# Copies of x into the later blocks issued by SyncE, spread over the groups, in a graph layer with residual and norm

### What does this kernel compute?

```python
def reference(x, src, dst, W1, b1, W2, b2):      # x (50000, 512) float32; src, dst (25000,), sorted by dst
    agg = jax.ops.segment_sum(x[src], dst, num_segments=50000)
    h = x + agg
    y = jax.nn.relu(h @ W1 + b1) @ W2 + b2
    return layernorm(x + y)                      # eps 1e-5, over the 512 columns
```

### What was edited?

SyncE issues the copies of blocks 1 to 6, at the head of its step for group c. The list for a step comes from `due_at`: all 10 pieces of block 1 and the first 8 of block 2's 20 go before the first loads of h_block, the other 12 of block 2 at steps 0 and 1, and the last pieces of blocks 3, 4, 5 and 6 at steps 8, 20, 33 and 50. There is one semaphore for each block, and GpSimd waits for it ahead of the block's first column. A branch for edge lists in another order, which does not run on this input, is adapted to it and left out here.

```diff
--- before.py
+++ after.py
@@ -63,13 +63,23 @@
+    columns_beside_group = 4
+    due_at = [-1, -1] + [sum(groups_in[:s]) - cols_of[s] / columns_beside_group - 2 for s in range(2, n_blocks)]
...
-    n_copy_sems = 4
     n_nbr = 4
+    def pieces_at(c):
+        at = []
+        for s in range(1, n_blocks):
+            n = len(pieces_of(s))
+            at += [(s, q) for q in range(n) if floor(due_at[s - 1] + (due_at[s] - due_at[s - 1]) * q / n) == c]
+        return at
...
-        first_copied = sem("first_copied")
-        copied = sems("copied", n_copy_sems)
+        copied = sems("copied", n_blocks)
...
-            eng.dma_start(*rows).then_inc(semaphore, 16)
+            eng.dma_start(*rows).then_inc(copied[s], 16)
...
             for q in range(len(pieces_of(0))):
-                copy_piece(sp, 0, q, first_copied)
+                copy_piece(sp, 0, q)
...
-            for load in (load_x, load_h):
-                for c in range(2):
-                    for i in range(TPG):
-                        load(c, i)
+            def copy_pieces(c):
+                for s, q in pieces_at(c):
+                    copy_piece(sp, s, q)
+
+            for c in range(2):
+                for i in range(TPG):
+                    load_x(c, i)
+            copy_pieces(-1)
+            for c in range(2):
+                for i in range(TPG):
+                    load_h(c, i)
             for c in range(-1, last):
+                if c >= 0:
+                    copy_pieces(c)
                 for i in range(TPG):
                     load_h(c + 3, i)
...
-            def copies_beside(j):
-
-                s = block_of(j)
-                if s + 1 < n_blocks:
-                    done, n = j - col_at[s], len(pieces_of(s + 1))
-                    for at in range(pieces_to(s) + n * done // cols_of[s], pieces_to(s) + n * (done + 1) // cols_of[s]):
-                        wait(pool, copied[at % n_copy_sems], 16 * (at // n_copy_sems))
-                        copy_piece(pool, *pieces[at], copied[at % n_copy_sems])
-
-            def copies_landed(s):
-                for r in range(n_copy_sems):
-                    wait(pool, copied[r], 16 * len(range(r, pieces_to(s), n_copy_sems)))
+            def copy_landed(s):
+                pool.wait_ge(copied[s], 16 * len(pieces_of(s)))
...
             for j in range(n_first):
...
                 gather(j + n_nbr - 1)
-                copies_beside(j)
...
                 for j in range(n_first, n_cols):
                     if j == col_at[block_of(j)]:
-                        copies_landed(block_of(j))
+                        copy_landed(block_of(j))
                     pool.wait_ge(summed, 16 * j)
                     scatter(j)
                     if j + n_nbr - 1 < n_cols:
                         gather(j + n_nbr - 1)
-                    copies_beside(j)
```

More of the change, by code:

```diff
@@ L233, in load_block, with copy_piece @@
                               ).then_inc(semaphore, 16)
-        def copy_piece(eng, s, q, semaphore):
+        def copy_piece(eng, s, q):
             lo, hi = pieces_of(s)[q]
@@ L303, in scatter @@
                                         nbr[j % n_nbr][0:n, :], None, compute_op=ALU.add).then_inc(summed, 16)
-            pieces = [(s, q) for s in range(1, n_blocks) for q in range(len(pieces_of(s)))]
-            def pieces_to(s):
-                return sum(len(pieces_of(t)) for t in range(1, s + 1))
-            def copies_beside(j):
-                s = block_of(j)
-                if s + 1 < n_blocks:
-                    done, n = j - col_at[s], len(pieces_of(s + 1))
-                    for at in range(pieces_to(s) + n * done // cols_of[s], pieces_to(s) + n * (done + 1) // cols_of[s]):
-                        wait(pool, copied[at % n_copy_sems], 16 * (at // n_copy_sems))
-                        copy_piece(pool, *pieces[at], copied[at % n_copy_sems])
-            def copies_landed(s):
-                for r in range(n_copy_sems):
-                    wait(pool, copied[r], 16 * len(range(r, pieces_to(s), n_copy_sems)))
+            def copy_landed(s):
+                pool.wait_ge(copied[s], 16 * len(pieces_of(s)))
             n_first = cols_of[0]
@@ L327, in _ @@
             pool.wait_ge(rows_known, 1)
-            pool.wait_ge(first_copied, 16 * len(pieces_of(0)))
+            copy_landed(0)
             for j in range(n_first):
@@ L340, in add_one_by_one @@
                 pool.wait_ge(summed, 16 * n_first)
-                copies_landed(1)
                 for b in range(n_nbr):
@@ L373, in add_one_by_one @@
                 for s in range(n_blocks):
+                    copy_landed(s)
                     for lo in range(low_at[s], top_at[s], 16 * P):
@@ L379, in add_one_by_one @@
                         pool.wait_ge(one_moved, moved)
-                pool.inc_swdge_sem([summed], [16 * (n_cols - n_first)], mode="add")
-                pool.sem_inc(order_known, 1)
+                    if s == 0:
+                        pool.sem_inc(order_known, 1)
+                    else:
+                        pool.inc_swdge_sem([summed], [16 * cols_of[s]], mode="add")
             def add_columns():
```

### Where does the old version spend its time?

One profiled execution on the slowest core, in us unless ns is written; L12 is line 12 of the kernel. 1 busy time (PEld: TensorE's weight loads), 2 busy tenths in 40 slices (PEclk: granted clock), 3 DMA queues, 4 the chain that ended last, 5 costly groups with the idle time before them and its releaser, 6 DMA issues.

```text
span 2483.4 us, 36576 instructions
## 1 busy us (share of the span) xinstructions
PE 2371.0 (95%) x10962; PEld 1923.5 (77%) x10962; DVE 1472.1 (59%) x3192; ACT 1104.6 (44%) x1961; POOL 942.2 (38%) x851
## 2 busy tenths in 40 slices
PE   0398999999999999999999999999999999999999
PEld 0287888888888888888888888888888888888887
DVE  2155666666666666666666666666666666666665
ACT  1143444444444444444444444444444444444444
POOL 4555554555444444444455555555554000000000
PEclk9699999999999999999999999999999999999999
DMA  9999999999989889899766666666665444444432
GB/s 286 279 344 331 345 345 332 321 337 338 327 237 234 225 227 226 225 227 232 199 162 168 168 165 163 168 168 162 165 168 159 127 135 131 127 131 133 129 110 79
DMA packets 237820, 529.91 MB, mean 213 GB/s; under 512 B 40164, under 2 KB 40660, under 8 KB 234652
## 3 DMA queue, kind: packets, MB, share of 16 engines
q0 software_dynamic: 64688, 216.43, 34.2%
q1 hardware_dynamic: 114752, 210.20, 27.3%
q10 hardware_dynamic: 58348, 102.96, 12.1%
HBM read 368.55 MB, written 263.16 MB: 254 GB/s over the span
## 4 chain that ended last, share of the span: by engine, by line
PE 95%; DMA 4%; issue 1%; POOL 0%; SPq 0%; DVE 0%; ACT 0%; POOLq 0%; DVEq 0%
PE bank L633 44%; PE bank L620 44%; PE bank L608 7%; DMA h_block<-nbr,row_in 3%; DMA h_block<-in_x_dram 1%; DMA h_rows<-h_block 0%; SPq L240 0%; POOL h_block L302 0%; POOL nbr L294 0%; POOL h_block L240 0%; ACT o_mem L459 0%; SPq L232 0%; DVE bn_parts L579 0%; DVE y_mem L576 0%; ACT std L452 0%
## 5 line engine op out<-in xcount | busy, mean ns | idle before, releaser
L302 POOL DMA_INDIRECT h_block<-nbr,row_in x327 | 509.4, 1558 | 864.0 <-DMA h_block<-nbr,row_in 801.2
L620 PE MATMUL bank<-ht_hi,w_hi 128*128 128x512 f32 x1568 | 653.1, 417 | 0.6 <-DVE ht_lo L550 0.6
L633 PE MATMUL bank<-w_hi,r_hi 128*128 128x512 f32 x1564 | 620.2, 397 | 7.4 <-issue 7.4
L620 PE MATMUL bank<-ht_lo,w_hi 128*128 128x512 f32 x1568 | 621.6, 396 | 0.0
L633 PE MATMUL bank<-w_lo,r_hi 128*128 128x512 f32 x1564 | 619.6, 396 | 0.0
L633 PE MATMUL bank<-w_hi,r_lo 128*128 128x512 f32 x1564 | 619.2, 396 | 0.0
L620 PE MATMUL bank<-ht_hi,w_lo 128*128 128x512 f32 x1568 | 618.5, 394 | 0.0
L550 DVE TENSOR_TENSOR ht_lo<-bank,ht_hi 128x512 fp32r<-128x512 f32 x391 | 270.5, 692 | 520.1 <-ACT ht_hi L436 520.1
L436 ACT CAST ht_hi<-bank 128x512 fp32r<-128x512 f32 x391 | 229.5, 587 | 698.9 <-PE bank L608 698.9
L444 ACT ACTIVATE relu_f<-bank,b_col 128x512 f32<-128x512 f32 x392 | 269.5, 688 | 606.4 <-PE bank L620 605.7
L294 POOL DMA_INDIRECT nbr<-in_x_dram,edge_src x327 | 331.4, 1013 | 102.2 <-issue 99.3
(11 more groups left out here) (42 smaller groups left out, 1227.2 us busy)
## 6 DMA issues: line engine op xcount, KB each, us to landing
x_rows<-in_x_dram SPq DMA_DIRECT2D x391, 256.0 KB, 4.0
h_rows<-h_block SPq DMA_DIRECT2D x391, 256.0 KB, 2.9
out_dram<-o_mem ACTq DMA_DIRECT2D x390, 256.0 KB, 3.8
h_block<-in_x_dram POOLq DMA_DIRECT2D x190, 512.0 KB, 7.3
nbr<-in_x_dram,edge_src POOLq DMA_INDIRECT x327, 4.5
h_block<-nbr,row_in POOLq DMA_INDIRECT x327, 5.2
h_block<-in_x_dram SPq DMA_DIRECT2D x5, 512.0 KB, 6.8
y_mem<-in_L_gnn_W_dram SPq DMA_DIRECT2D x1, 1024.0 KB, 13.3
```

What stands on the lines that cost most here:

```text
L302: pool.indirect_dma_start(h_dram[s], bass.IndirectOffsetOnAxis(ap=row_in[0:n, j:j + 1], axis=0), nbr[j % n_nbr][0:n, :], None, compute_op= ...
L620: ins = nc.tensor.matmul(l1_ps[f % 2][:, 0:n], w[:, k, f * P:(f + 1) * P], h[:, k, 0:n], start=(t == 0 and k == 0), stop=(t == 2 and k == ...
L633: ins = nc.tensor.matmul(l2_ps[i % 2][:], r[:, k, i * P:(i + 1) * P], w[:, k, :], start=(t == 0 and k == 0), stop=(t == 2 and k == kb_n - 1))
```

### How fast was the old version?

| what | before |
|---|---|
| time, median of three runs | 2487.51 us |
| the profiled execution's own time | 2485.04 us |
| its span | 2483.4 us |
| TensorE matmul busy | 2371.0 us (95%) |
| VectorE busy | 1472.1 us (59%) |
| ScalarE busy | 1104.6 us (44%) |
| GpSimd busy | 942.2 us (38%) |
| GpSimd's DMA queue, share of the 16 engines | 34.2% |
| SyncE's DMA queue, share of the 16 engines | 27.3% |
| chain that ended last, by engine | PE 95%, DMA 4%, issue 1% |
| TensorE waiting for h_rows | 46.0 us in 3 waits, longest 40.0 us |

### What was predicted before the run?

TensorE, busy 95% of the span, was taken as the bound: 2487.5 us less 14 (start, net of block 2), plus 4 (block 4) and 2 (block 5), gives about 2479 us, range 2461 to 2499.

### Faster or slower?

Slower: a run takes 2.6% more time than it did.

The changed kernel took 2552.51 us (median of four runs, 2550.2 to 2556.27) where the kernel before took 2487.15 us beside it: a ratio of 1.0264, interval 1.0246 to 1.0281. It is 65 us slower, far above the range of the prediction.

What follows compares the result with a forecast made beforehand.

Steps and rivals of the forecast that it cites:

- That TensorE is the bound and only its idle time can move: Whole kernel: TensorE is busy for 95% of the span, so the change can move only its waits.
- Start, 18 us earlier: Block 1's eight columns take 42 us and begin perhaps 2 us earlier; second stretch of products starts some 18 us earlier.
- Given back at block 2, 3 to 4 us: At block 2's sums, TensorE's 7.44 us wait stays or grows by 3 to 4 us, leaving about 14 of 18 us.
- Block 4, 4 us: At block 4, 258 us for 39 columns allow 6.6 us each; columns expected at about 6.7, so 4 us lost.
- Block 5, 2 us: At block 5, columns have 6.0 us each and need 6.0, so 2 us lost.
- The way to slower, 2498 us: Columns stay at 7.2 us, blocks 2 and 4 stall 12 and 20 us more: 2498 us; slower by over 0.2%: 0.23.
- The budget in groups: Later blocks: time between TensorE groups, about 24.2 us each, divided by columns; block 4 gets 6.6 us a column, block 5 6.0.

### Why was the prediction wrong?

The cause of the loss: the change ties the last copy of each block to a TensorE group that comes too late. GpSimd then stands idle, 314 us in all against 52 before, and the sums of blocks 2, 3 and 4 are finished after SyncE needs them. SyncE waits in order, with x loads behind it, and TensorE stalls 24.1, 7.75 and 34.1 us, 66.0 us in place of 7.4. Putting the same late beginnings into the kernel before, with GpSimd still issuing every copy, gave 2549 us and stalls of 72.0 us; moving the last copies of blocks 3, 4 and 5 earlier by 2, 4 and 5 steps in the changed kernel gave 2511 us and left one stall, of 34.9 us at block 2; with block 2's copies also issued earlier, beside block 1's columns, it was 2499 us, 10.8 us above the kernel before. Leaving the schedule as it was and taking the x loads out from behind SyncE's wait gave 2513 us.

- **That TensorE is the bound and only its idle time can move** held: 58.6 us more of stalls, 0.9 us at the start and 6.5 us of matmul time make the 66.0 us between the spans. The 6.5 us were not in the sum. They go with TensorE's clock after a stall: the granted clock was 0.50 (1.2 of 2.4 GHz) from 921 to 927 us, right behind the 34 us of idling, and 0.99 in the 33 us after, and the first twelve products took 5.46 us in place of 2.8. In the whole execution 21.8 us of matmul time ran at 0.50, where it was 8.4 us before; the 13.4 us more would have taken half at full clock, which makes 6.7 us (an estimate).

The windows of the changed kernel around the end of that stall (stretch, its length, busy us of each engine, PEclk, DMA share, GB/s):

```profile
900.00:921.00 21.00, 0.00 (x0) 0.00 (x0) 0.78 (x3) 0.00 (x0) 7.72 (x6) 0.50 0.64 141
921.00:927.00 6.00, 5.10 (x12) 4.04 (x13) 4.33 (x10) 2.38 (x4) 0.00 (x0) 0.50 1.11 414
927.00:960.00 33.00, 33.00 (x154) 26.76 (x153) 19.90 (x42) 15.33 (x27) 0.00 (x0) 0.99 0.88 297
```

- **Start, 18 us earlier: failed.** The eight columns of block 1 did become cheaper (5.9 us in place of 7.1) and the load of h_rows behind them came in 2.7 us, not 7.6. But I had them begin 2 us earlier, and they began 14.6 us later. Eighteen copies of 512 KB went out from 22.6 us on, took 18.6 us each to land (median), and shared the DMA engines with the first block's scatters, which took 11.4 us each in place of 7.5, and with dst_after, which held back the flag that every load of h_block waits for: 68.8 us in place of 52. The first block's last scatter landed at 67.7 us, so either of the two alone would have held block 1 back about as long. With only 10 copies there the flag came at 55.4 us and the second stretch 3 us earlier, but the stalls behind it grew and the time was 2557 us.
- **Given back at block 2, 3 to 4 us: mis-sized.** The forecast had the stall through SyncE's wait stay at 7.4 us or grow by 3 to 4, because block 2's last copies go out only after block 1's sums. The mechanism was right, down to the stall through SyncE's waiting x loads. Its first scatter came 28.8 us behind block 1, not 22, and each column took 7.0 us, not 6.3. The stall was 24.1 us, 16.7 more than before.
- **Block 3: left out.** I took its sums to be in time and gave it no term; its last copy went out at 316.8 us, in step 8, its columns began at 324 us, and it stalled TensorE by 7.75 us.
- **Block 4, 4 us: the largest miss.** I worked out that 258 us were there for 39 columns, 6.6 us each, and that a column beside copies had taken 7.2. That budget was right: TensorE stopped 262 us after block 4's first scatter. Then I let the columns run at about 6.7 "in a queue of their own", which nothing measured supported. They took 7.5, and the stall was 34.1 us. The trace of before showed the DMA engines full while block 4 was summed (330 GB/s, a share of 1.01), and with SyncE issuing the copies they were as full (313 GB/s, 0.99) as long as copies ran. Nor was it GpSimd's queue that made columns slow beside copies: they took 8.2 us each beside SyncE's copies, five or six at a time, and 7.25 beside GpSimd's, one or two at a time. Only the last eight, with no copies beside them, took 5.1. The Trainium skill (DMA: Bandwidth & Descriptors, "Issuing engines are not separate DMA queues") says that DMAs issued from SyncE, ScalarE and GpSimd run on the same 16 engines and interleave. This case agrees as far as it goes: a queue of their own made the columns no faster, 7.5 us where they had taken 7.25. With the late beginning alone, put into the kernel before, the stall at this block was 24.3 us; about 10 us of the 34.1 go with the slower columns.
- **Block 5, 2 us:** it had the time that was worked out, its columns took 6.0 us, and it did not stall.
- **The way to slower, 2498 us** (full DMA engines, columns still at 7.2 us beside copies), came nearest to what happened, and was too cheap: it priced blocks 2 and 4 at 12 and 20 us more where they cost 16.7 and 34.1, kept the gain at the start and had nothing for block 3. Its own terms, 12 and 20 less 18 for the start, give 2501.5 us.

The budget in groups was the useful part of the argument and should have decided it. At blocks 2, 4 and 5 it came out with no slack or less, and at blocks 2 and 4 it was settled by a pace that nothing had measured. A stall is never won back, while slack that is left over is worth nothing, so errors of the pace do not cancel.

### What carries over to other kernels?

When work is moved from an engine that paces itself (copies beside its own columns) to one that keeps another engine's pace (a step for each group of TensorE), work out for each hand-over the time between the last input and the need, divide it by the steps, and compare that with the pace measured under the same DMA load; where it does not fit at the measured pace, it stalls. Leave slack there, and start early: here moving the last copies by a few steps was worth 41 us and cost no byte. And where an in-order issuer waits for a late event, look at what stands behind the wait: loads that have nothing to do with it held TensorE for more than half of these stalls.

### What did the runs show of the hardware that was not expected?

- Bursts from one issuer delayed another's scatters more than copies in small lots did. At block 4, 57 copies in 245 us, issued by SyncE five or six in a row, made a column take 8.2 us, and the worst scatter 14.0 us to land; 70 copies in 276 us, issued by GpSimd one or two at a time, had made it 7.25 and 9.0. At the start, behind 18 copies issued in 11.4 us, the first block's scatters took a median of 11.7 us to land, and 7.1 before, beside ten copies issued two at a time. Issuer and lot size changed together, so neither is shown to be the cause alone. The Trainium skill (DMA: Bandwidth & Descriptors, "Queues, rings and completion order") says that each DMA engine goes round the queues that have work, a packet at a time. By that rule a queue of its own does not shield small transfers from large ones, and the landing times agree; no run here isolates the rule.
- The copy of dst_after, 110 KB in three DMAs, is slow for its size: from its issue to VectorE's use of it 23 us went by before the change (27.0 to 50.25 us), 42 us with 18 copies in SyncE's queue (25.0 to 67.03) and 29 us with 10 (24.8 to 53.62). The Trainium skill (DMA: Bandwidth & Descriptors, "Why a DMA increments its semaphore by 16 and not by 1") says that a DMA of 127 partitions is put on a single DMA engine, and the largest of the three has 127. No run here shows on which engines it ran, or tried another split.
